# Pixel chunks and first tiles in finer pieces, parts of gamma and beta stored from ScalarE, 20 early tokens

### Which function is being tuned?

```python
concat = jnp.concatenate((x, lu, ru, ld, rd), axis=1)
mean = jnp.mean(concat, axis=(1, 2, 3), keepdims=True)
var = jnp.var(concat, axis=(1, 2, 3), keepdims=True)
normed = (concat - mean) * jax.lax.rsqrt(var + EPS)
normed = normed * gamma[None] + beta[None]
y = jax.lax.conv_general_dilated(normed, W, window_strides=(PATCH, PATCH), padding='VALID', ...)
y = y + b[None, :, None, None]
...
h = _L0_tok_ref(x, gamma, beta, W, b)
h = h + _L0_attn_ref(_layernorm(h, axis=-1), Wq, Wk, Wv)
h = h + _L0_ffn_ref(_layernorm(h, axis=-1), Ws, bs, W1, b1, W2, b2)
```

### Which lines change?

The pixels come in nine chunks, seven of 16 images and two of 8. The first row of tiles is loaded in two pieces (7 and 6 tokens), the second in three (4, 3 and 6), with pixel chunks between them. The twelve stores of the parts of gamma and beta, and the loads of the first two rows of them, are issued by ScalarE's queue instead of SyncE's, in the midst of its squares and scalings. Six groups (20 tokens) are early instead of five, five of them ahead of the sums' matmuls and one behind. Within a step of the steady loop ScalarE evacuates ahead of scaling weights. The factor of the sums moves into the matmul's column, and the chain to the deviation is reordered.

```diff
-IMAGE_CHUNKS = 8
+CHUNK_AT = [0, 16, 32, 48, 64, 80, 96, 112, 120, IMAGES]
+IMAGE_CHUNKS = len(CHUNK_AT) - 1
...
-        AHEAD = 5
+        AHEAD = 6
+        ROW_BEGINS = 7
...
+                def load_x(row, first=0, last=GRID):
+                    n, of_row = TILES_IN * IMAGES, row * GRID
+                    return sp.dma_start(x[:, row % 2, first * n:last * n],
+                                        x_dram[:, (of_row + first) * n:(of_row + last) * n])
...
-                load_x(0)
-                for c in range(4, IMAGE_CHUNKS):
+                load_x(0, 0, ROW_BEGINS).then_inc(s_xa[0], 16)
+                image_chunk(4)
+                image_chunk(5)
+                load_x(0, ROW_BEGINS).then_inc(s_x[0], 16)
+                for c in range(6, IMAGE_CHUNKS - 1):
                     image_chunk(c)
-                load_x(1)
+                load_x(1, 0, GROUP_N[0]).then_inc(s_xa[1], 16)
+                image_chunk(IMAGE_CHUNKS - 1)
+                load_x(1, GROUP_N[0], ROW_BEGINS).then_inc(s_xb, 16)
+                load_x(1, ROW_BEGINS).then_inc(s_x[1], 16)
...
-                gb = kept.gb.rearrange("(q r) (t e) -> t q r e", q=2, e=D)
-                for j in range(2):
-                    sp.wait_ge(s_ch, 6 * (j + 1))
-                    for q in range(2):
-                        for at, n in ((0, 3), (3, 2), (5, 1)):
-                            sp.dma_start(gb[T_AT[j]:T_AT[j] + T_N[j], q, at:at + n, :],
-                                         part[0:T_N[j], j, q, 0:n, :]).then_inc(s_gbw, 16)
-                sp.wait_ge(s_gbw, 16 * 12)
-                sp.wait_ge(s_set, SET)
-                load_parts(0)
-                load_parts(1)
-
                 for row in range(1, GRID):
                     sp.wait_ge(s_tok, GRID * row)
...
+                def store_parts(j):
+
+                    act.wait_ge(s_ch, 6 * (j + 1))
+                    gb = kept.gb.rearrange("(q r) (t e) -> t q r e", q=2, e=D)
+                    for q in range(2):
+                        for at, n in ((0, 3), (3, 2), (5, 1)):
+                            act.dma_start(gb[T_AT[j]:T_AT[j] + T_N[j], q, at:at + n, :],
+                                          part[0:T_N[j], j, q, 0:n, :]).then_inc(s_gbw, 16)
+
+                def load_parts(row):
+                    n = GRID * D
+                    if row == 0:
+                        act.wait_ge(s_gbw, 16 * 12)
+                        act.wait_ge(s_set, SET)
+                    act.dma_start(gbr[0:PARTS, row, :], kept.gb[:, row * n:(row + 1) * n]).then_inc(s_gb[row], 16)
 
                 def scale_weights(t):
...
                 for t in range(4):
                     scale_weights(t)
-                for c in range(4, IMAGE_CHUNKS):
+                for j in range(2):
+                    store_parts(j)
+                upto = 4
+                for c, tokens_then in ((4, 8), (5, 13), (6, 14), (7, 15), (8, EARLY)):
                     square_edges(c)
-                    for t in range(2 * c - 4, 2 * c - 2):
+                    for t in range(upto, tokens_then):
                         scale_weights(t)
-                for t in range(2 * IMAGE_CHUNKS - 4, EARLY):
-                    scale_weights(t)
+                    upto = tokens_then
+                    if c == 5:
+                        for row in range(2):
+                            load_parts(row)
                 for k in range(ALL_GROUPS + 4):
+                    if k < ALL_GROUPS:
+                        evacuate(k)
                     if AHEAD + k < ALL_GROUPS:
                         for t in tokens_of(AHEAD + k):
                             scale_weights(t)
-                    if k < ALL_GROUPS:
-                        evacuate(k)
                     if k >= 4:
                         write_hnT(k - 4)
 
...
+                nc.gpsimd.memset(share5[:, :], 3.0 / PIXELS).then_inc(s_set, 1)
...
-                    b = slice(half * IMAGES // 2, (half + 1) * IMAGES // 2)
+                    chunks = [FIRST_CHUNKS, IMAGE_CHUNKS][half]
+                    b = slice(half * CHUNK_AT[FIRST_CHUNKS], CHUNK_AT[chunks])
...
-                    if c == IMAGE_CHUNKS // 2:
+                    if c == FIRST_CHUNKS:
...
 
-                then(nc.vector.tensor_scalar(s12[:, 0:1], sum_ps, 0.6 / PIXELS, None, ALU.mult))
-                nc.vector.tensor_scalar(s12[:, 2:3], ssq_ps, 0.6 / PIXELS, TOK_EPS, ALU.mult, ALU.add)
-                then(nc.vector.tensor_tensor(s12[:, 3:4], s12[:, 0:1], s12[:, 0:1], ALU.mult))
-                then(nc.vector.tensor_tensor(s12[:, 4:5], s12[:, 2:3], s12[:, 3:4], ALU.subtract))
-
-                then(nc.vector.tensor_scalar(s12[:, 5:6], s12[:, 4:5], TOK_EPS, None, ALU.max))
+                then(nc.vector.tensor_copy(s12[:, 0:1], sum_ps))
+                then(nc.vector.scalar_tensor_tensor(out=s12[:, 4:5], in0=s12[:, 0:1], scalar=s12[:, 0:1], in1=ssq_ps,
+                                                    op0=ALU.mult, op1=ALU.subtract))
+
+                nc.vector.tensor_scalar(sv[:, 0:1], s12[:, 0:1], -1.0, None, ALU.mult)
+                then(nc.vector.tensor_scalar(s12[:, 6:7], s12[:, 4:5], -1.0, TOK_EPS, ALU.mult, ALU.add))
+                then(nc.vector.tensor_scalar(s12[:, 5:6], s12[:, 6:7], TOK_EPS, None, ALU.max))
                 dve.wait_ge(s_pow, 1)
-                nc.vector.tensor_scalar(sv[:, 0:1], s12[:, 0:1], -1.0, None, ALU.mult)
                 then(nc.vector.tensor_tensor(sv[:, 1:2], s12[:, 5:6], rstd_img[:, :], ALU.mult))
                 then(nc.vector.tensor_copy(sp3[:, :, 0], sv[:, :]))
                 then(nc.vector.tensor_tensor(svr[:, 0, :], sv[:, :], sp3[:, :, 0], ALU.subtract))
 
...
+                    if j == 0 and at + n <= ROW_BEGINS or q == GROUPS:
+                        pe.wait_ge(s_xa[j], 16)
+                    elif q == GROUPS + 1:
+                        pe.wait_ge(s_xb, 16)
+                    elif at == 0 or j < 2:
                         pe.wait_ge(s_x[j % 2], 16 * (j // 2 + 1))
 
...
-                for q in range(GROUPS):
+                for q in range(AHEAD - 1):
                     early_products(q)
                 pe.wait_ge(s_sums, 4)
-                five = kept.col(C_MULT + 4)
-                nc.tensor.matmul(sum_ps, sums[:, 0, :], five, start=True, stop=True)
-                nc.tensor.matmul(ssq_ps, sums[:, 1, :], five, start=True, stop=True).then_inc(s_sum_ps, 1)
-                for q in range(GROUPS, AHEAD):
-                    early_products(q)
+                pe.wait_ge(s_set, SET)
+                nc.tensor.matmul(sum_ps, sums[:, 0, :], share5[:, :], start=True, stop=True)
+                nc.tensor.matmul(ssq_ps, sums[:, 1, :], share5[:, :], start=True, stop=True).then_inc(s_sum_ps, 1)
+                early_products(AHEAD - 1)
```

More of the change, by code:

```diff
@@ L155, in tokens @@
         EDGE = TOKENS - INNER
-        PER_CHUNK = IMAGES // IMAGE_CHUNKS
+        FIRST_CHUNKS = 5
         x_img = hnT[:, :].rearrange("p (b t) -> p b t", t=TOKENS)
@@ L192, in tokens @@
         mhalf = sb("minus_half", [128, 4])
+        share5 = sb("five_of_all_pixels", [128, 1])
         eps = sb("eps", [128, 4])
@@ L203, in tokens @@
         s_x, s_gb = ([sem(f"{n}{i}") for i in range(2)] for n in ("x_row_loaded", "parts_row_loaded"))
+        s_xa = [sem(f"x_row{i}_begun") for i in range(2)]
+        s_xb = sem("x_row1_second_group")
         s_set, s_idb = sem("constants_set"), sem("ident_cast")
@@ L213, in tokens, with images @@
         s_hn, s_tp, s_hnT = sem("hn_ready"), sem("hn_transposed"), sem("hnT_written")
-        SET = 4
+        SET = 5
+        def images(c):
+            return slice(CHUNK_AT[c], CHUNK_AT[c + 1])
         T_AT, T_N = [0, 128], [128, TOKENS - 128]
         ALL_GROUPS = GROUPS * GRID
-        AHEAD = 5
+        AHEAD = 6
+        ROW_BEGINS = 7
         def group(q):
@@ L249, in image_chunk @@
                 def image_chunk(c):
[L250 to L255, removed]
+                    at = slice(CHUNK_AT[c] * TOKENS, CHUNK_AT[c + 1] * TOKENS)
+                    sp.dma_start(hnT[:, at], x_img_dram[:, at]).then_inc(s_img[c], 16)
+                def load_x(row, first=0, last=GRID):
+                    n, of_row = TILES_IN * IMAGES, row * GRID
+                    return sp.dma_start(x[:, row % 2, first * n:last * n],
+                                        x_dram[:, (of_row + first) * n:(of_row + last) * n])
                 def load_parts(row):
@@ L300, in _ @@
                     if row + 1 < GRID:
-                        load_x(row + 1)
+                        load_x(row + 1).then_inc(s_x[(row + 1) % 2], 16)
                         if row == 1:
@@ L315, in square_edges @@
                 def square_edges(c):
-                    b = slice(c * PER_CHUNK, (c + 1) * PER_CHUNK)
+                    b = images(c)
                     act.wait_ge(s_img[c], 16)
@@ L443, in image_moments @@
                     dve.wait_ge(s_img[c], 16)
```

(13 more changed lines are left out.)

### What does the profiler show before the change?

One profiled execution on the slowest core, in us unless ns is written; L12 is line 12 of the kernel. 1 busy time (PEld: TensorE's weight loads), 2 busy tenths in 40 slices (PEclk: granted clock), 3 DMA queues, 4 the chain that ended last, 5 costly groups with the idle time before them and its releaser, 6 DMA issues. The chain is left out here.

```text
span 914.1 us, 27036 instructions
## 1 busy us (share of the span) xinstructions
PE 816.5 (89%) x7876; PEld 751.3 (82%) x7889; DVE 727.9 (80%) x2874; ACT 600.5 (66%) x1378; POOL 581.3 (64%) x670
## 2 busy tenths in 40 slices
PE   3569999999699999999999999249999999999994
PEld 2569999999488888989889999238999999999983
DVE  5779999999678777777777778737888888888872
ACT  2658999999544444444444444038899898989982
POOL 3429999999204655666656557705666666687764
PEclk9779999999799999999999999669999999999997
DMA  9957988984414333322222222322332323233320
GB/s 357 426 204 271 327 305 286 332 292 172 146 32 127 98 87 93 89 77 68 68 73 74 70 70 59 98 56 64 86 88 83 90 76 86 76 90 85 90 71 5
DMA packets 74800, 122.20 MB, mean 134 GB/s; under 512 B 14845, under 2 KB 63359, under 8 KB 72026
## 3 DMA queue, kind: packets, MB, share of 16 engines
q1 hardware_dynamic: 60058, 98.06, 32.3%
q0 software_dynamic: 14080, 22.55, 8.2%
q10 hardware_dynamic: 576, 0.54, 0.2%
HBM read 85.77 MB, written 36.29 MB: 134 GB/s over the span
## 5 line engine op out<-in xcount | busy, mean ns | idle before, releaser
L807 POOL DMA_INDIRECT rows_by_expert<-attn_payload,attn_row_index x192 | 194.5, 1013 | 162.6 <-DVE attn_row_index L1060 108.4
L1406 POOL DMA_INDIRECT out<-ffn_out_rows,ffn_rows x184 | 201.6, 1096 | 108.0 <-DVE ffn_x_n L1467 64.9
L618 PE MATMUL bank<-tok_scaled_weights,tok_x_row 128*128 128x128 f32 x1216 | 144.8, 276 | 4.0 <-DVE tok_scaled_weights L539 3.5
L618 PEld LDWEIGHTS bank<-tok_scaled_weights,tok_x_row 128*128 128x128 f32 x1216 | 140.6, 192 | 7.4 <-DVE tok_scaled_weights L539 6.1
L1435 ACT ACTIVATE ffn_gelu<-bank,b_sb 128x256 f32<-128x256 f32 x368 | 143.8, 481 | 2.6 <-PE bank L1536 2.6
L406 POOL TENSOR_SCALAR tok_scaled_weights<-tok_w,tok_gamma 128x128 f32<-128x128 f32 x169 | 116.7, 700 | 23.1 <-PE bank L603 19.3
L1552 PE MATMUL bank<-w_hi,ffn_gelu_hi 128*128 x736 | 131.1, 219 | 0.0
L1484 DVE TENSOR_TENSOR ffn_gelu_lo<-ffn_gelu,ffn_gelu_hi 128x1024 f16<-128x1024 f32 x92 | 112.7, 1225 | 22.7 <-ACT ffn_gelu_hi L1446 20.6
L1554 PE MATMUL bank<-w_hi,ffn_gelu_lo 128*128 x736 | 130.3, 219 | 0.0
L1553 PE MATMUL bank<-w_lo,ffn_gelu_hi 128*128 x736 | 130.2, 219 | 0.0
L336 ACT ACTIVATE tok_scaled_weights<-tok_w,tok_gamma 128x128 f32<-128x128 f32 x355 | 115.6, 388 | 19.1 <-PE bank L603 8.9
(11 more groups left out here) (206 smaller groups left out, 1976.1 us busy)
## 6 DMA issues: line engine op xcount, KB each, us to landing
tok_x_row<-x_tiles SPq DMA_DIRECT2D x13, 3328.0 KB, 12.3
ffn_rows<-rows_by_expert SPq DMA_DIRECT2D x92, 132.0 KB, 2.2
hnT<-x_img SPq DMA_DIRECT2D x8, 1352.0 KB, 22.2
h_rows<-tok_h_row SPq DMA_DIRECT2D x13, 832.0 KB, 13.1
attn_h_in<-h_rows SPq DMA_DIRECT2D x64, 117.0 KB
attn_w_ffn_f<-w SPq DMA_DIRECT2D x8, 512.0 KB, 3.9
attn_h_in<-h_rows SPq DMA_DIRECT2D x128, 26.0 KB
rows_by_expert<-attn_payload,attn_row_index POOLq DMA_INDIRECT x192
```

Of the source, the lines that this page charges most:

```text
L618: last = nc.tensor.matmul(o, tile(t, k), wg[:, t % 4, k, :], start=False, stop=k == TILES_IN - 1 and i == n - 1)
L807: nc.gpsimd.indirect_dma_start(out=kept.by_expert[:, :], out_offset=bass.IndirectOffsetOnAxis(ap=idx[0:n, b % 4, 3 * j + k:3 * j + k + 1], ...
L1406: nc.gpsimd.indirect_dma_start(out=out[:, :], out_offset=bass.IndirectOffsetOnAxis(ap=pay[:, j % SLOT_UNROLL, k, D + 3:D + 4].bitcast(I32) ...
```

### How fast was the old version?

| | us |
|---|---|
| median of 3 executions | 915.61 |
| lowest, highest | 914.88, 916.33 |
| profiled execution, its own time | 916.01 |
| its span | 914.1 |
| TensorE busy in the span | 816.5 (89%) |
| VectorE busy | 727.9 (80%) |
| ScalarE busy | 600.5 (66%) |
| GpSimd busy | 581.3 (64%) |

### What did the forecast say?

The prediction took a chain in the first 69 us (pixels, VectorE's moments, sums on TensorE, parts back, banks closed) as the bound. About 6 us gained there and 1.9 us lost make about -4 us: 911.5 us, range 907.5 to 918.0.

### What happened to the run time?

The edit cost 1.2% of the run time.

The changed kernel takes 926.15 us (median of 4 executions, 925.94 to 926.69) against 915.69 us before (4 executions, 914.88 to 916.33). The ratio is 1.0116, with a 95% interval of 1.0098 to 1.0133: slower by about 10.5 us.

What follows compares the result with a forecast made beforehand.

Steps and rivals of the forecast that it cites:

- It issues the twelve stores, about 0.97 us each on SyncE's queue (seven in 6.80 us): ScalarE's work before the sums: issuing twelve stores at about 0.97 us each, part of reaching 52 to 57 us.
- The rest of that sum: ScalarE's work from 26.7 us: scaling weights of 17 tokens, not 13, before the sums, at about 1.2 us each.
- The rival that was named: Small stores land near 57 us, ScalarE waits before squaring chunks 6 to 8; sums 62 us, kernel 920; slower: chance 0.18.
- Chunk 4 of the pixels some 3.7 us sooner, by loading only 7 of 13 tokens' tiles ahead of it: Pixel loads: chunk 4, before at 33.74 us, lands some 3.7 us sooner; VectorE's sums could be ready at about 52.5 us.
- From the sums to token 20's products in 8.5 us: TensorE: sums' matmuls at 54 us, three early tokens left after them, token 20 near 62.5 us; about 6 us gained.
- The order of evacuation within it changes little: Steady loop after token 20: cadence near 3.2 us a group, TensorE almost full, stays whatever the order of evacuation.
- One more group after the last product, 1.9 us lost: End of token stage: six early groups leave one more to normalise, 0.64 + 0.85 us and an aggregate on VectorE.

### Why was the prediction wrong?

The prediction was 911.5 us, in a range of 907.5 to 918.0, with a chance of 0.18 for slower by over 0.2%. The kernel took 926.15 us against 915.69 before.

**The main cause is the move of the twelve stores of the parts of gamma and beta to ScalarE's queue.** From 25.60 to 55.50 us ScalarE was held at issuing those stores. Meanwhile it could neither square the edges of the pixels' chunks nor scale weights: a chunk that had landed at 30.26 us was squared at 55.54. So the sums over each image's pixels, which every group of tokens needs before it can be closed, reached TensorE at 74.36 us instead of 56.22. With the stores and loads of the parts alone moved, in the kernel of before, the time was 926.40 us (before 914.72 beside it). With that part alone taken back from the changed kernel it was 911.31 us.

**The step that failed: "It issues the twelve stores, about 0.97 us each on SyncE's queue (seven in 6.80 us)", one of the terms that added up to 52 to 57 us for the sums' matmuls.** That priced twelve issues at 11.6 us. They took 32 us from first to last. The 0.97 came from seven issues between 52 and 59 us, when the large loads were nearly through (DMA share 0.35, then 0.08) and six of the seven were stores of 41 rows, which drained at the pace of one DMA engine. It was the pace of a queue that empties, and not what an issue takes by itself: the first four in the changed kernel took 0.41 to 0.51 us. And ScalarE issues the stores from 24 us on, when the DMA share is 0.96 to 1.0. The trace of the kernel before held the warning: all twelve on SyncE's queue spanned 23.66 us, from 35.11, with one issue of 11.08 us. It cost nothing there, since SyncE has no other work and the parts were back in time; on ScalarE the same waiting is on the path. The rest of that sum was about right: behind the hold ScalarE took 17.2 us (55.50 to 72.68) for thirteen tokens' weights and the squares, where the forecast had 1.2 us a token, 15.6, and nothing for the squares.

**Why the issues were slow.** Two things were shown. First, the two queues' packets went out one for one (216 and 217 in 5 us), those of the stores 256 bytes, those of the loads some 6 to 10 KB. Second, the six stores of 41 rows ran at the pace of one DMA engine: 71 to 74 packets a us with the loads over, and 52 in 5 us beside short loads, of which each engine handled 59. With rows cut into 105 and 64 alone, the issues ended at 47.8 us and the kernel took 916.51 us. With the loads' pieces cut to 2.0 to 2.7 KB alone, they ended at 57.9 us and it took 927.85 us. With both, they ended at 33.1 us and it took 906.49 us.

The Trainium skill bears on the first in "DMA: Bandwidth & Descriptors", section "Queues, rings and completion order": an engine goes round robin between the queue rows with work and drains a whole packet, typically some 9 to 17 descriptors, before it switches. The traces agree that turns are taken, but here the turn passed after a single piece, and the measurement decides. The Trainium skill bears on the second on the same page, section "Why a DMA increments its semaphore by 16 and not by 1": a transfer uses the largest number of engines up to 16 that divides the slowest dimension of both its sides. By that rule it is 1 engine for 41 rows, 15 for 105 and 16 for 64; for 41 rows the trace agrees, with 7.7% of 16 engines busy while those stores drained, their packets in single file.

**The rival that was named had the right place but the wrong mechanism and price.** The prediction's way to a slower kernel let ScalarE wait for the small stores to land, ahead of chunk 6 of the pixels, with the sums at 62 us and 920 us in all. The hold came at the issues, ahead of chunk 4, and the sums came at 74.36 us, 12 us later than that; the wait for landing cost nothing, as the loads of parts were issued at 65.70 us with no wait. The Trainium skill, "DMA: Bandwidth & Descriptors", section "Issuing engines are not separate DMA queues", says that a second issuing engine saves sequencer time, "which is usually small relative to the DMA itself". Here the measurement decides: that time was 30 us of ScalarE's.

**Chunk 4 of the pixels some 3.7 us sooner, by loading only 7 of 13 tokens' tiles ahead of it: right.** It landed 3.48 us sooner (30.26 for 33.74). With the stores back on SyncE the sums' matmuls came at 52.41 us, where 52.5 was forecast for the sums. But that gained little: the first banks then waited 6.74 us for the parts of gamma and beta, which SyncE stored until 59.3 us. The forecast had not asked which input of that matmul would come last once the sums were early. Where the parts were early too (both cuts above, stores on ScalarE), token 20's products began at 62.47 us, where 62.5 was forecast.

**From the sums to token 20's products in 8.5 us: 1.4 us too long.** It took 7.09 us (74.36 to 81.45).

**"The order of evacuation within it changes little": wrong.** ScalarE's evacuation of a bank ahead of its scaling of the next weights, alone in the kernel of before, took 911.21 us against 915.04. The stretch from token 20 to the last product fell from 161.21 to 156.56 us. So the changed kernel hides a gain of about 4.2 us behind its loss (157.04 us), and with the stores back on SyncE its 911.31 us is no better than that swap alone.

**One more group after the last product, 1.9 us lost: right in kind, 1.45 us measured** (from the last product to attention 14.27 us instead of 12.82). The row of a group's normalising that it rested on stayed as it was, 0.85 us. Five early groups instead of six, with the stores on SyncE, brought that tail back to 12.80 us but made no measurable difference to the kernel: 910.94 us against 911.31.

**What stays open.** Which limit holds an issue was not tried. Where issues were held on ScalarE's queue, that began after four to six stores, and the last of the twelve always ended when 1,877 or 1,878 of the 2,028 pieces had gone out, in four kernels with stores of 41 rows.

### What carries over to other kernels?

An engine that computes should issue transfers only where the DMA queues have room: the cost of an issue is what it takes in that stretch of the trace, not in a quiet one, and a queue of its own does not get small packets past another queue's large ones. Look at the row count of each transfer: here the stores of 41 rows, a prime number, drained at the pace of a single DMA engine. In a pipelined loop on an in-order engine, put first the instruction that another engine's chain waits for; here that swap was worth 4 us by itself.

### What did the runs show of the hardware?

- The packets of two queues alternated one for one on full DMA engines, at each of the sizes tried: 216 and 217, 341 and 341 in 5 us with 6 to 10 KB against 256 bytes, 704 and 692 with about 2.6 KB.
- Stores of 41 rows drained at about 17 GB/s and 7.7% of 16 engines' time, one packet of 256 bytes about every 14 ns. With 105 and 64 rows instead, and the long packets kept, the kernel took 916.51 us instead of 926.15.
- The first four stores on a free queue were issued in 0.41 to 0.51 us each; the next were held, up to 14.76 us for one, and the profile calls the idle time of the held engine "issue".
- TensorE's granted clock was 0.50 after it had stood idle from 34 to 57 us, the lower of its two levels (1.2 and 2.4 GHz), stayed at 0.50 from 56 to 62 us, and was 0.95 from 62 to 66 us.
